# Moving a layer norm's row scaling from VectorE to ScalarE, and its moments into the stage before

### What is the reference?

```python
def _layernorm(x, axis=-1, eps=1e-05):
    m = jnp.mean(x, axis=axis, keepdims=True)
    v = jnp.var(x, axis=axis, keepdims=True)
    return (x - m) / jnp.sqrt(v + eps)

# layer 0: x = x + local_attention(xn) + dense experts(xn)
...
xn = _layernorm(x, axis=-1)
x = x + causal_attention(xn, ...) + swiglu_experts(xn, ...)
# inside swiglu_experts:
logits = xf @ router_w.T + expert_bias          # 8 experts
rw, sel = jax.lax.top_k(logits, TOPK)           # TOPK = 2
```

### What does the change do?

The reciprocal deviation is split from the variance into a function of its own. The moments of tiles 0 to 27 are computed by VectorE in the last two steps of the local attention, around the additions of the last tiles; those of tiles 28 to 31 in the router stage, between the groups. VectorE also makes shift = -mean * rstd there, and ScalarE makes the normalised rows as Identity(rstd * x + shift), one group ahead of its evictions. ScalarE's loop of the router stage is unrolled.

```diff
--- before.py
+++ after.py
@@ -163,9 +163,8 @@
     chain.end(last - first)
 
 
-def emit_moments(nc, chain, st, mean, rstd, tmp):
-
-    chain.start(0)
+def emit_variance(nc, chain, st, mean, tmp):
+
     v, y, t = tmp
 
     chain.mark(nc.vector.tensor_tensor(mean, st[:, :, 1], st[:, :, 4], ALU.add))
@@ -175,7 +174,13 @@
     chain.mark(nc.vector.tensor_scalar(v, v, 1.0 / C, None, ALU.mult))
     chain.link(nc.vector.scalar_tensor_tensor(t, y, 0.25, y, ALU.mult, ALU.mult))
     chain.link(nc.vector.tensor_tensor(v, v, t, ALU.add))
-    emit_rstd(nc, chain, v, rstd, tmp)
+
+
+def emit_moments(nc, chain, st, mean, rstd, tmp):
+
+    chain.start(0)
+    emit_variance(nc, chain, st, mean, tmp)
+    emit_rstd(nc, chain, tmp[0], rstd, tmp)
     chain.end(1)
 
 
@@ -535,13 +540,15 @@
 
         (vg_done, vg_spread, vgw_done, vgw_out, front, front_x, gmin_ready, gsum_ready, grec_ready, v_done, vp_ready, sg_done, gs_ready,
          gexp_done, gpn_ready, gpT_done, gpT_ready, s_done, smin_ready, exp_done, recip_ready, p_ready, pT_done, pT_out, o_done,
-         oT_ready, y_done, x_done) = sems(
+         oT_ready, y_done, x_done, stats_done, moments_own) = sems(
             nc, ctx, "vg_done vg_spread vgw_done vgw_out front front_x gmin_ready gsum_ready grec_ready v_done vp_ready sg_done gs_ready "
             "gexp_done gpn_ready gpT_done gpT_ready s_done smin_ready exp_done recip_ready p_ready pT_done pT_out o_done "
-            "oT_ready y_done x_done")
+            "oT_ready y_done x_done stats_done1 moments_own")
         bS, bP, bO, bV = core.bank[0:4], core.bank[4:6], core.bank[6], core.bank[7]
         bY, bG = bO, bV
         FRONT = 2
+        EARLY = NT - CH
+        early = [n[:, 0:EARLY] for n in m.nt]
         wraw = sb("wraw", [P, 2, H1 // 2, P])
         (wraw_in, w_other, w_high) = sems(nc, ctx, "wraw_in w_other w_high")
         PIECE = H1 // 2 * P // NT
@@ -643,7 +650,10 @@
             def stats(it):
 
                 dve.wait_ge(x_done, it + 1)
-                emit_tile_stats(nc, core.x, m.st, it)
+                emit_tile_stats(nc, core.x, m.st, it).then_inc(stats_done, 1)
+
+            moments = Chain(dve, moments_own)
+            moments.start(0)
 
             def step(it, u):
 
@@ -661,8 +671,13 @@
                     smallest(it, u, 2)
                     smallest(it, u, 3)
                     normalise(it, u, 1)
+                if isinstance(it, int) and it == NT:
+                    dve.wait_ge(stats_done, EARLY)
+                    emit_variance(nc, moments, m.st[:, 0:EARLY, :], m.mean[:, 0:EARLY], early)
                 if live(it - 2):
                     add(it - 2)
+                if isinstance(it, int) and it == NT:
+                    emit_rstd(nc, moments, early[0], m.rstd[:, 0:EARLY], early)
                 if live(it):
                     global_normalise(it)
                 if live(it - 2):
@@ -854,16 +869,18 @@
             return ctx.enter_context(nc.sbuf_tensor(name, shape, dt))
 
         rw = sb("rw", [P, E]); eb = sb("eb", [P, E])
-        mean = sb("mean1", [P, NT]); rstd = sb("rstd1", [P, NT])
-        nt0 = sb("nt10", [P, NT]); nt1 = sb("nt11", [P, NT]); nt2 = sb("nt12", [P, NT])
+        mean, rstd = m.mean, m.rstd
+        LATE = slice(NT - CH, NT)
+        late = [n[:, LATE] for n in m.nt]
         xn = sb("xn1", [P, NT, C])
+        shift = sb("shift1", [P, NT])
         causf = sb("causf", [P, P]); earlier = sb("earlier", [P, P])
         lg = sb("logits1", [P, NT, E])
         top = sb("top1", [P, NT, 8]); idx = sb("idx1", [P, NT, 8], U32)
         (w_in, pool_own, own, norm_done, turned, xs_ready, xh_out, xl_out, logits_done,
-         logits_out, xn_stored, first_stage) = sems(
+         logits_out, xn_stored, first_stage, shift_ready) = sems(
             nc, ctx, "w1_in pool_own1 own1 norm_done1 turned1 xs_ready1 xh_out xl_out logits_done1 "
-            "logits_out1 xn_stored first_stage")
+            "logits_out1 xn_stored first_stage shift_ready1")
 
         bT, bG = core.bank[0:2], core.bank[2:4]
         block = ctx.enter_context(nc.Block())
@@ -901,7 +918,6 @@
         @block.vector
         def _(dve):
             chain = Chain(dve, own)
-            emit_moments(nc, chain, m.st, mean[:], rstd[:], (nt0[:], nt1[:], nt2[:]))
             chain.start(0)
             dve.wait_ge(w_in, 2 * 16)
 
@@ -922,15 +938,20 @@
                 for t in range(it * CH, (it + 1) * CH):
                     nc.vector.max_index(idx[:, t, :], top[:, t, :], lg[:, t, :])
 
+            def shifts(ts):
+                nc.vector.scalar_tensor_tensor(shift[:, ts], mean[:, ts], -1.0, rstd[:, ts], ALU.mult, ALU.mult).then_inc(shift_ready, 1)
+
+            shifts(slice(0, NT - CH))
             for it in range(NC_):
-                for t in range(CH):
-                    n = it * CH + t
-                    last = nc.vector.tensor_scalar(xn[:, n, :], core.x[:, n, :], mean[:, n:n + 1], rstd[:, n:n + 1], ALU.subtract, ALU.mult)
-                last.then_inc(norm_done, 1)
                 if it > 0:
                     low_part(it - 1)
                 if it > 1:
                     choose(it - 2)
+                if it == 1:
+                    emit_variance(nc, chain, m.st[:, LATE, :], mean[:, LATE], late)
+                if it == 2:
+                    emit_rstd(nc, chain, late[0], rstd[:, LATE], late)
+                    shifts(LATE)
             low_part(NC_ - 1)
             choose(NC_ - 2)
             choose(NC_ - 1)
@@ -940,11 +961,27 @@
 
         @block.scalar
         def _(act):
+            act.wait_ge(shift_ready, 1)
+
+            def normalise(it):
+
+                for t in range(CH):
+                    n = it * CH + t
+                    last = nc.scalar.activation(xn[:, n, :], core.x[:, n, :], ACT.Identity, bias=shift[:, n:n + 1], scale=rstd[:, n:n + 1])
+                last.then_inc(norm_done, 1)
+
+            normalise(0)
+
             def step(it, u):
+                if it + 2 == NC_:
+                    act.wait_ge(shift_ready, 2)
+                if it + 1 < NC_:
+                    normalise(it + 1)
                 act.wait_ge(turned, it + 1)
                 nc.scalar.activation(m.xT[:, bass.ds(it * (CH * P), CH * P)], bT[u][:], ACT.Copy).then_inc(xs_ready, 1)
                 nc.scalar.activation(m.xh[:, bass.ds(it * (CH * P), CH * P)], bT[u][:], ACT.Copy).then_inc(xh_out, 1)
-            steps(act, NC_, step)
+            for it in range(NC_):
+                step(it, it % 2)
 
         @block.tensor
         def _(pe):
@@ -1959,6 +1996,8 @@
         core = Core(nc, ctx)
         m = Shared()
         m.st = ctx.enter_context(nc.sbuf_tensor("st", [P, NT, 6], F32))
+        m.mean, m.rstd = ctx.enter_context(nc.sbuf_tensor("mean1", [P, NT], F32)), ctx.enter_context(nc.sbuf_tensor("rstd1", [P, NT], F32))
+        m.nt = [ctx.enter_context(nc.sbuf_tensor("nt10", [P, NT], F32)), ctx.enter_context(nc.sbuf_tensor("nt11", [P, NT], F32)), ctx.enter_context(nc.sbuf_tensor("nt12", [P, NT], F32))]
         m.xnd = nc.dram_tensor("rows_of_tokens", (T, C), F32, kind="Internal").ap()
         m.xd = nc.dram_tensor("rows_of_slots", (BLOCKS * P, ROW), F32, kind="Internal").ap()
         m.yt = nc.dram_tensor("results_of_tokens", (2 * T + BLOCKS * P, C), F32, kind="Internal").ap()
```

### What did one profiled run look like?

How to read it: one execution, slowest core, us unless ns; L and a number is a source line. 1 busy time by engine, 2 the same in 40 slices (tenths; PEclk the granted TensorE clock), 3 DMA queues, 4 the chain that set the end, 5 groups by cost and what they waited for, 6 DMA issues and landing times. The chain is left out here.

```text
span 1821.7 us, 49389 instructions
## 1 busy us (share of the span) xinstructions
PE 1709.8 (94%) x15940; PEld 1273.8 (70%) x15941; DVE 1423.3 (78%) x3546; ACT 1163.2 (64%) x3365; POOL 290.8 (16%) x629
## 2 busy tenths in 40 slices
PE   4888999997799999999999999999999999999997
PEld 2445777776577777777777777777777777777776
DVE  5888899997688888887888888888888887754445
ACT  1115999996366766766776677677677676633441
POOL 2223343340001001001001001001000000002551
PEclk9998999997599999999999999999999999999998
DMA  2008000001201001001001001001001000031225
GB/s 65 1 0 157 2 0 0 0 0 35 77 25 48 24 23 46 23 23 46 23 23 44 25 23 43 26 23 42 27 23 40 29 23 28 13 82 48 71 66 153
DMA packets 78964, 67.10 MB, mean 37 GB/s; under 512 B 15289, under 2 KB 67138, under 8 KB 78914
## 3 DMA queue, kind: packets, MB, share of 16 engines
q1 hardware_dynamic: 74562, 57.42, 10.8%
q0 software_dynamic: 4352, 9.05, 1.4%
HBM read 22.25 MB, written 18.25 MB: 22 GB/s over the span
## 5 line engine op out<-in xcount | busy, mean ns | idle before, releaser
L1365 DVE TENSOR_REDUCE smin<-psum 128x1 f32<-128x768 f32 (+7 forms) x512 | 369.0, 752 | 112.1 <-PE psum L1186 109.0
L1484 ACT ACTIVATE prob_long<-psum,smin 128x1024 f32<-128x1024 f32 (+3 forms) x256 | 243.6, 953 | 142.4 <-DVE smin L1365 142.2
L1202 PE MATMUL psum<-ident,prob_long 128*128 128x128 f32 x1664 | 236.5, 277 | 9.5 <-ACT probT_short L1493 9.3
L678 ACT ACTIVATE prob<-psum,smin 128x128 f32<-128x128 f32 x512 | 220.4, 713 | 24.2 <-DVE smin L613 23.7
L1202 PEld LDWEIGHTS psum<-ident,prob_long 128*128 128x128 f32 x1664 | 184.8, 141 | 37.4 <-issue 32.2
L1493 ACT ACTIVATE probT_long<-psum 128x512 f32<-128x512 f32 x256 | 152.4, 595 | 88.0 <-PE psum L1202 85.9
L1220 PE MATMUL psum<-probT_long,v 128*64 128x256 f32 (+1 forms) x1792 | 207.8, 371 | 0.0
L678 ACT ACTIVATION_READ_ACCUMULATOR prob<-psum,smin 128x1 f32 x512 | 199.2, 554 | 0.0
L1374 DVE TENSOR_SCALAR prob_long<-prob_long,recip 128x1024 f32<-128x1024 f32 (+3 forms) x256 | 171.0, 668 | 9.1
L1220 PEld LDWEIGHTS psum<-probT_long,v 128*64 128x64 f32 x1792 | 123.0, 136 | 61.2 <-issue 16.5
L1183 PE MATMUL psum<-kh,qh 64*128 64x512 f32 (+3 forms) x768 | 159.1, 404 | 4.1 <-issue 1.0
(11 more groups left out here) (248 smaller groups left out, 3652.5 us busy)
## 6 DMA issues: line engine op xcount, KB each, us to landing
xsb<-xT SPq DMA_DIRECT2D x33, 512.0 KB, 3.1
ws<-wqk SPq DMA_DIRECT2D x33, 256.0 KB, 2.3
rows_of_slots<-zero SPq DMA_DIRECT2D x9, 528.0 KB, 8.0
xg<-rows_of_slots SPq DMA_DIRECT2D x18, 264.0 KB
rows<-rows_of_tokens SPq DMA_DIRECT2D x64, 64.0 KB, 1.9
yg<-results_of_tokens SPq DMA_DIRECT2D x16, 256.0 KB, 3.9
rows_of_tokens<-xn SPq DMA_DIRECT2D x8, 256.0 KB, 2.3
out_x<-x SPq DMA_DIRECT2D x8, 256.0 KB, 2.5
```

Source lines behind the costliest of these rows:

```text
L678: last = nc.scalar.activation(prob[:, h, :], bS[g][:, (h % Q4) * P:(h % Q4 + 1) * P], ACT.Exp, bias=smin[:, h:h + 1], scale=-1.0, accum_ou ...
L1202: last = nc.tensor.transpose(bank[:, (k - first) * P:(k - first + 1) * P], prob[j % 2][:, h, k * P:(k + 1) * P], core.ident[:])
L1365: nc.vector.tensor_reduce(smin[:, j, h:h + 1], logit_bank(j, h)[:, 0:n], AX.X, ALU.min).then_inc(smin_ready, 1)
L1484: nc.scalar.activation(prob[j % 2][:, h, 0:n], logit_bank(j, h)[:, 0:n], ACT.Exp, bias=smin[:, j, h:h + 1], scale=-1.0, accum_out=sums[:, ...
```

### How fast was the old version?

| | us |
|---|---|
| three runs: median (lowest to highest) | 1817.9 (1816.87 to 1821.1) |
| the profiled execution: time | 1823.6 |
| its span | 1821.7 |

### Did it help?

Slower: a run takes 3.1% more time than it did.

| | us |
|---|---|
| after, four runs: median (lowest to highest) | 1874.1 (1870.2 to 1882.4) |
| before, four runs, the three shown above among them | 1819.5 (1816.9 to 1825.7) |
| ratio after to before, 95% interval | 1.0306 (1.0282 to 1.0330) |
| the profiled execution after: time | 1870.2 |
| its span (before: 1821.7) | 1868.4 |

What follows compares the result with a forecast made beforehand. The prediction took TensorE and VectorE to be both nearly full in the router stage; 0.9 us at the front and 1.27 us of TensorE's gaps made 2.2 us, from 1817.9 to 1815.7 us, range 1810.5 to 1819.5.

Steps and rivals of the forecast that it cites:

- TensorE's gaps: Steady part of the router stage: only TensorE's idle gaps go, 22.35 - 21.08 = 1.27 us saved.
- VectorE's wait for the router's bias: Front of the router stage: bias lands at 439.0 us, TensorE starts at about 440.5, 0.9 us saved of 4.
- ScalarE's group: Router stage: four rows and two evictions of 0.54 us on ScalarE, about 2.3 us, under the present period of 2.8.
- the full clock within the stage: Router stage: gapless TensorE may get full clock; ScalarE's 2.3 us then sets the period, 4 us more saved, about 1811.
- The sum is 2.2 us: Whole kernel: 0.9 us at the router stage's front plus 1.27 in its steady part, from 1817.9 to 1815.7 us.
- The strongest way to slower: Router stage: at 0.6 us a ScalarE row, groups take 3.5 us, not 2.8; about 1822.6 us; slower given 0.08.

### Why was the prediction wrong?

The main cause: the change put 30 more instructions (450 instead of 420) ahead of ScalarE's loop in the causal attention, a stage that it does not touch. In its new place code is loaded in each trip: some five instruction packets of 8.2 KB a trip, 94 on the queue in all instead of 24. ScalarE stands 3.0 us behind each of the 14 backward branches and 0.75 us a little later, TensorE waits for ScalarE, and a trip takes 71.5 to 73.3 us instead of some 68.8; only the last, with no branch back behind it, does not. The 15 trips together grew by 53.0 us, the stage by 52.4. Thirty small copies, put into the kernel before at the same point, cost 59 us and brought the same 94 packets; put into the changed kernel, they moved its loop on once more and took the loss away (1821.4 us beside 1824.8 of the kernel before); behind the loop they left the changed kernel at 1879.1.

The Trainium skill's page "Runtime: NRT & Kernel Launch", in "Instruction fetch mechanics", has the rule that bears on this: a taken branch whose target is outside the loaded window has to wait for a DMA of the target's page. The trace agrees, with 3.01 us of idle time directly behind the branch and an instruction packet that is loaded within it. The same section of the Trainium skill speaks of refills in 16 KiB blocks; the instruction packets of this queue were of 8.2 KB (0.65 MB in 79), and the measurement decides.

The prediction step by step:

- *TensorE and VectorE are both nearly full in the router stage, so taking the rows off VectorE gains only TensorE's gaps, 1.27 us.* Right in size, in part by luck: the stretch fell from 22.35 to 21.04 us, 1.31, but the gaps gave 0.84 of it (1.27 to 0.43); the other 0.47 is TensorE's busy time, which fell from 21.08 to 20.61 and was taken as fixed.
- *The moments vanish under the local attention's tail, but VectorE's wait for the router's bias eats most of it; 0.9 us is left.* Right in mechanism, with a term mis-sized: 0.41 us was left. The bias landed 2.5 us after its issue (2.6 was used) and VectorE stood 3.25 us for it. But four ScalarE rows took 1.6 us (3.18 for eight), where 1.1 to 1.3 was assumed from VectorE's rate; TensorE began 1.8 us after the first of them. A row has a median of 494 ns and starts every 0.4 us. The Trainium skill's page "ScalarE: Activation LUTs", in "What ACT_TABLE_LOAD costs", gives 186 ns, 0.833 ns per element and 93 ns for each operand of one value per partition; for 128 elements and two such operands an estimate from it is 479 ns, and the shortest row took 478.
- *ScalarE's group is about 2.3 us and stays under the period.* This missed. The rows alone take 1.6 us, and from 443.5 to 454 us ScalarE was busy for all of 10.50 us, TensorE for 10.43, with a group every 2.49 us: ScalarE's group is the whole period. That TensorE's group is as long, so that this cost nothing, is luck.
- *TensorE without gaps may be granted the full clock within the stage.* It was not: 0.50 throughout, as before.
- *The sum is 2.2 us, so nothing else moves.* This is the step that failed: the causal attention was put at nothing without a reason, and it grew by 52.4 us. For what it counted the sum was near: the stage gained 0.41 + 1.31 = 1.72 us in the trace, and with the loop in a good place the changed kernel measured 0.16% faster, 2.9 us (1.3 to 4.7). But it took the stages that share no line with the diff to be unchanged, and the engine's code ahead of their loops was not unchanged.
- *The strongest way to slower: a ScalarE row of 0.6 us makes ScalarE the bound, 1822.6 us.* That did not happen, and it would have missed the size by far. No wait in the profile before hinted at the real way: ScalarE had no idle time put down to issue in that loop, and q14 was at 24 packets. The program's list had the number, 30 instructions ahead of a loop of 252; that this place is a bad one, only the runs tell (4 instructions more than before and 60 more cost nothing).

### What carries over to other kernels?

A diff that changes how many instructions stand in an engine's program ahead of a long loop can change the cost of that loop, even in another stage; count the instructions ahead of the loop before and after, and treat a long loop on the pacing path as a risk of its own. The mark in this profile was idle time put down to "issue" at the first instruction of the loop's body, at each branch back, together with more packets on an instruction queue; a few fillers ahead of the loop, hidden in the engine's idle time, show at once whether its place is the cause, and here they were also the cure. A small gain should not be judged before that is ruled out: this change was worth some 2.9 us (1.3 to 4.7) and measured as a loss of 55.

### What did the runs show of the hardware that was not expected?

Thirty one-column ScalarE copies took 2.91 us, 0.1 us each, and moved the kernel's time by 59 us up (the kernel before, 1824.8 to 1883.7) or 58 down (the changed kernel, 1879.1 with the copies behind the loop, 1821.4 with them ahead of it), by the place at which a loop of 252 instructions came to lie. In the loop's bad place TensorE lost more than its idle time (41.0 of the 53.0 us): in eight of the 14 pauses the granted clock then fell from 1.00 to 0.50 for a while, and its busy time in such a trip rose from 68.1 to about 69.5 us. One of them, in which TensorE stood idle for 3.26 us (the third number from the end is the granted clock):

```profile
687.10:691.20 4.10, 1.04 (x10) 0.80 (x8) 2.04 (x5) 1.10 (x3) 1.22 (x2) 1.00 0.40 148
691.20:694.60 3.40, 3.20 (x16) 2.90 (x16) 1.50 (x5) 1.73 (x6) 0.00 (x0) 0.50 0.09 27
694.60:757.00 62.40, 62.16 (x522) 45.93 (x522) 51.42 (x111) 42.75 (x103) 2.44 (x6) 1.00 0.05 17
```

Ahead of 836.2 us TensorE stood idle for the same 3.26 us and the clock stayed at 1.00; why some pauses lower it and others do not, no run here settles.
